# The softplus of a selective scan: its logarithm as one ScalarE operation

### What is the reference?

```
dt    = clip(softplus(low_rank @ W_dt2 + b_dt2), 1e-7, 1e6)   # per batch: 128 channels x 256 positions
decay = exp(dt * A[:, n])                                     # n = 0..15
h[t]  = decay[t] * h[t-1] + input[t]                          # the scan; then y = sum_n C[n] * h_n
softplus(z) = max(z, 0) + log(1 + exp(-|z|))
```

### Which lines change?

The four squares and five fused products go. In their place one ScalarE activation computes log(u + 1) in place on u, at the offset `SCAN_U` of each batch, and `scan_softplus` adds it. The constants of the polynomial go too.

```diff
-            def scan_squares(b, first):
+            def scan_logarithm(b):
                 act.wait_ge(sem("L2a_u"), 2 * b + 2)
-                if b:
-                    act.wait_ge(sem("L2a_series"), b)
-                for k in range(first, first + 2):
-                    nc.scalar.activation(squares[:, k, :], u_of(b), ACT.Square, bias=log_shift[:, k:k + 1], scale=LOG_SCALE)\
-                      .then_inc(sem("L2a_q"), 1)
+                nc.scalar.activation(u_of(b), u_of(b), ACT.Ln, bias=onesf[:, 0:1]).then_inc(sem("L2a_log"), 1)
...
                         scan_small_exponential(0)
-                        scan_squares(0, 0)
-                        scan_squares(0, 2)
+                        scan_logarithm(0)
...
                 decays(0)
-                scan_squares(1, 0)
-                scan_squares(1, 2)
+                scan_logarithm(1)
                 decays(1)
...
-                    if (b := due(t, SCAN_RATIO, 4)) is not None and b >= 2:
-                        scan_squares(b, 2)
                     if (b := due(t, SCAN_U, 4)) is not None:
-                        scan_squares(b, 0)
+                        scan_logarithm(b)
...
-            def scan_series(b, first, last):
-
-                for i in range(first, last):
-                    if i == 0:
-                        dve.wait_ge(sem("L2a_u"), 2 * b + 2)
-                        ins = nc.vector.scalar_tensor_tensor(series, u_of(b), LOG_ROOT, u_of(b), ALU.subtract, ALU.mult)
-                    else:
-                        dve.wait_ge(sem("L2a_q"), 4 * b + i)
-                        ins = nc.vector.scalar_tensor_tensor(series, squares[:, i - 1, :], LOG_PARTS[i - 1][1], series,
-                                                             ALU.add, ALU.mult)
...
             def scan_softplus(b):
-                dve.wait_ge(sem("L2a_series"), b + 1)
+                dve.wait_ge(sem("L2a_log"), b + 1)
...
-                line.step(nc.vector.scalar_tensor_tensor(z_of(b), z_of(b), 0.0, series, ALU.max, ALU.subtract))
+                line.step(nc.vector.scalar_tensor_tensor(z_of(b), z_of(b), 0.0, u_of(b), ALU.max, ALU.add))
...
-                    if t == -1:
-                        scan_series(1, 0, 3)
...
-                    if (b := due(t, SCAN_RATIO, 4)) is not None and b >= 2:
-                        scan_series(b, 0, 3)
-                    if b := due(t, SCAN_SERIES, 4):
-                        scan_series(b, 3, 5)
```

More of the change, by code:

```diff
@@ L221 @@
 W_X_AT, W_V_AT, W_Y_AT, W_LAST = -5, -4, 4, 5
-SCAN_X, SCAN_PROJECT, SCAN_STEP_SIZE, SCAN_U, SCAN_RATIO, SCAN_SERIES, SCAN_DT = -9, -8, -7, -6, -5, -4, -3
+SCAN_X, SCAN_PROJECT, SCAN_STEP_SIZE, SCAN_U, SCAN_DT = -9, -8, -7, -6, -3
 SCAN_START, SCAN_CROSS, SCAN_Y, SCAN_OUT, SCAN_STATS, SCAN_DONE = -2, 2, 4, 6, 7, 8
@@ L230 @@
 STAGES = ORDER
-LOG_ROOT, LOG_SCALE = 2.4194707425046156, 0.48723226089924426
-LOG_PARTS = ((-0.9918850628266984, 0.2904928761906005), (-0.5069436691520021, 0.7378365641687619),
-             (0.07727219974878878, 0.686452519544989), (0.5119895265136734, 0.20871187744273326))
 TURNED = [s for s in ORDER if s in ATTNS and ATTNS[s].turned_scores]
@@ L541, in z_of @@
             return OT[:, 6 + b % 2, :]
-        low_rank, series = OT[64:128, 4, :], xs[:, :, :].rearrange("p j c -> p (j c)")
+        low_rank = OT[64:128, 4, :]
         crossed, summed_x = (XB[:, k, :, :].rearrange("p j d -> p (j d)") for k in range(2))
@@ L559, in u_of @@
             return (OT[:, 5, :], KT[:, 6, :])[b % 2]
-        diag, most, log_shift = KT[:, 7, 0:P], KT[:, 7, P:P + 1], KT[:, 7, P + 1:P + 5]
-        squares = masks[:, :].rearrange("p (k c) -> p k c", k=4)
+        diag, most = KT[:, 7, 0:P], KT[:, 7, P:P + 1]
         inverse_rest, inverse_parts = On[0:64, 0, 0:P], On[0:64, 0, P:2 * P]
@@ L2558, in scan_small_exponential @@
                 if b >= 2:
-                    act.wait_ge(sem("L2a_series"), b - 1)
                     act.wait_ge(sem("L2a_dt"), b - 1)
@@ L3431, in scan_constants @@
                 line.did(nc.vector.memset(most, 1e6))
-                for k in range(4):
-                    line.did(nc.vector.memset(log_shift[:, k:k + 1], LOG_PARTS[k][0]))
                 line.did(nc.vector.memset(crossed[:, S - 1:S], 0.0))
@@ L3503, in L1f @@
                         scan_sized(0)
-                    elif b == 5:
-                        scan_series(0, 0, 3)
                     elif b == 6:
-                        scan_series(0, 3, 5)
                         scan_softplus(0)
```

### What did one profiled run look like?

One profiled execution on the slowest core, in us unless ns is written; L12 is line 12 of the kernel. 1 busy time (PEld: TensorE's weight loads), 2 busy tenths in 40 slices (PEclk: granted clock), 3 DMA queues, 4 the chain that ended last, 5 costly groups with the idle time before them and its releaser, 6 DMA issues.

```text
span 1726.8 us, 34149 instructions
## 1 busy us (share of the span) xinstructions
PE 1509.5 (87%) x12661; PEld 1083.3 (63%) x12661; DVE 1231.5 (71%) x2790; ACT 997.9 (58%) x2035; POOL 594.2 (34%) x800
## 2 busy tenths in 40 slices
PE   6588878789998898789999899998889999989975
PEld 5344436678787555567788667665549984755542
DVE  1688864697776798447888577758844448659888
ACT  4499943367666577356766255547754443157765
POOL 2455535578887021342222223220001111511223
PEclk9799979899999999989999999999988999799985
DMA  3200121200000000000000100000000000000000
GB/s 134 112 14 13 38 93 37 63 10 2 1 1 1 2 2 2 8 14 25 1 1 1 59 2 2 2 13 2 2 2 1 1 10 1 1 19 2 2 1 25
DMA packets 14788, 31.08 MB, mean 18 GB/s; under 512 B 1537, under 2 KB 10017, under 8 KB 13857
## 3 DMA queue, kind: packets, MB, share of 16 engines
q1 hardware_dynamic: 13602, 26.81, 4.5%
q0 software_dynamic: 1024, 2.10, 0.4%
HBM read 22.60 MB, written 6.29 MB: 17 GB/s over the span
## 4 chain that ended last, share of the span: by engine, by line
PE 49%; DVE 13%; POOL 13%; issue 12%; ACT 11%; DMA 1%; SPq 0%; POOLq 0%; DVEq 0%; ACTq 0%
PE PS L1488 5%; PE PS L1541 4%; POOL big L866 4%; ACT big L2361 4%; PE PS L1813 3%; DVE negmax L2938 3%; PE PS L1802 3%; POOL big L854 3%; PE PS L1891 3%; ACT big L2339 2%; PE PS L1989 2%; PE PS L1563 2%; POOL big L862 2%; PE PS L1391 2%; PE PS L1467 2%
## 5 line engine op out<-in xcount | busy, mean ns | idle before, releaser
L2339 ACT ACTIVATE big<-PS 128x1024 f32<-128x1024 f32 (+1 forms) x256 | 249.3, 974 | 157.4 <-PE PS L1495 156.9
L2938 DVE TENSOR_REDUCE negmax<-PS 128x4 f32<-128x1024 f32 x192 | 234.8, 1223 | 57.6 <-PE PS L1488 52.9
L1488 PE MATMUL PS<-KS,QS 32*128 32x256 f32 (+1 forms) x1152 | 133.4, 316 | 33.5 <-DVE negmax L2938 21.0
L1488 PEld LDWEIGHTS PS<-KS,QS 32*128 32x128 f32 x1152 | 87.3, 186 | 106.7 <-ACT big L2339 76.1
L740 POOL TENSOR_TENSOR rstd<-veps,mhalf 128x2 f32<-128x2 f32 x72 | 51.4, 714 | 249.5 <-DVE veps L2812 240.0
L1495 PE MATMUL PS<-QS,KS 32*128 32x256 f32 (+1 forms) x1152 | 133.8, 319 | 1.4 <-ACT big L2339 1.4
L1541 PE MATMUL PS<-big,V 128*32 128x256 f32 (+1 forms) x2048 | 133.6, 379 | 0.3 <-DVE V L3030 0.3
L766 POOL TENSOR_TENSOR res<-resb,XB 128x256 f32<-128x256 f32 x24 | 17.4, 727 | 254.7 <-ACT resb L2425 254.7
L2957 DVE SCALAR_TENSOR_TENSOR QT<-PS,wint 128x1024 f32<-128x1024 f32 x64 | 77.3, 1220 | 17.7 <-PE PS L1433 17.0
L808 POOL TENSOR_SCALAR KT<-QT 128x1024 f32<-128x1024 f32 x64 | 66.6, 1040 | 66.5 <-DVE QT L2957 63.3
L1495 PEld LDWEIGHTS PS<-QS,KS 32*128 32x128 f32 x1152 | 84.7, 187 | 5.5 <-issue 3.7
(11 more groups left out here) (498 smaller groups left out, 4086.4 us busy)
## 6 DMA issues: line engine op xcount, KB each, us to landing
W<-in_wpack SPq DMA_DIRECT2D x1, 4180.0 KB, 14.0
W<-in_wpack SPq DMA_DIRECT2D x1, 2560.0 KB, 8.7
W<-in_wpack SPq DMA_DIRECT2D x1, 2449.5 KB, 9.3
y_rows<-one_more SPq DMA_DIRECT2D x1, 2048.0 KB, 9.4
masks<-in_mask SPq DMA_DIRECT2D x8, 256.0 KB, 2.9
x_rows<-x_tok SPq DMA_DIRECT2D x16, 128.0 KB, 2.0
W<-in_wpack SPq DMA_DIRECT2D x1, 1538.0 KB, 6.4
x_tok<-in_x SPq DMA_DIRECT2D x1, 1024.0 KB, 4.8
```

Of the source, the lines that this page charges most:

```text
L1488: mm = nc.tensor.matmul(PS[:, MAXB[half], o], QS[r, bm % 2, tm, j * P:(j + 1) * P], KS[r, bm % 2, tm, k], start=not a.causal, stop=last)
L2339: nc.scalar.activation(PX[:, T % 2, 2 * p:2 * p + 2, 0:cols], PS[:, exp_banks(g)[0]:exp_banks(g)[0] + 2, 0:cols], ACT.Exp, scale=a.scale). ...
L2938: ins = nc.vector.tensor_reduce(negmax[:, h:h + 2, :].rearrange("p h j -> p (h j)"), banks.rearrange("p h (j k) -> p (h j) k", j=2), AX.X, ...
```

### How long did it take before?

| what | us |
|---|---|
| median of 3 runs | 1720.66 |
| the profiled execution's own time | 1728.67 |
| its span | 1726.8 |
| mean granted TensorE clock | 0.942 |
| TensorE / VectorE / ScalarE / GpSimd busy in the span | 1509.5 / 1231.5 / 997.9 / 594.2 |
| first and last start of the 32 scans (line 3524) | 775.2 and 952.7 |
| 825 to 850 us: TensorE / VectorE / ScalarE / GpSimd busy, clock | 23.89 / 21.79 / 18.61 / 6.49, 1.00 |
| 740 to 775 us: the same | 30.79 / 16.39 / 21.76 / 15.51, 0.88 |

### What happened to the run time?

The edit saved 0.82% of the run time.

| what | before | after |
|---|---|---|
| median of 20 runs, us | 1724.65 | 1706.52 |
| lowest and highest, us | 1709.70, 1733.23 | 1699.18, 1718.33 |
| profiled span, us | 1726.8 | 1701.9 |
| mean granted TensorE clock | 0.942 | 0.955 |

The ratio is 0.9918 with a 95% interval of 0.9895 to 0.9941: faster by 0.8%, about 14.1 us of 1724.65 us. The ratios in this document compare the fast runs of two kernels as a whole and are not the quotients of the medians, which here lie 18.1 us apart.

A forecast was written before the change was run, and what follows sets the result against it. TensorE was taken to bound the scan stage; about 7.7 us from its waits for VectorE's scan and 1 to 2 us from batch 0's part in the stage before made 9 us, so 1712 us, between 1701 and 1727 us.

The forecast's parts named there:

- The wait in the tight step: Scan stage, once per batch: without two VectorE products the scan starts about 1.2 us earlier, covering TensorE's 1.11 us wait; about 7.7 us.
- The three products of the other step: Scan stage, VectorE: three removed products per batch lie where TensorE runs without a gap, so they bring nothing.
- ScalarE's table loads end in its idle time: Scan stage: if exponential and logarithm share no table, two more loads per batch, 2.56 us; ScalarE's idle time holds the increase.
- The way to the slower side: Scan stage: second load delays decays for VectorE's next scan, reaching TensorE; 20 us less 7.7 us, 1733 us; chance 0.08 (slower by over 1%).
- 1 to 2 us in the stage before: Stage before the scan, batch 0: four squares, 1.71 us, leave ScalarE ahead of a Silu, a 0.42 us logarithm enters.

### Why was the prediction right in its mechanism and short in its size?

The prediction was faster by about 9 us, 1712 us, counted from a median of 1720.66 us over 3 runs. Measured was a ratio of 0.9918 (0.9895 to 0.9941), a gain of 14.1 us (10.2 to 18.1 us); the medians of 20 runs were 1724.65 and 1706.52 us. The direction and the cause were right, and the size was too small. The main cause of the gain: two of VectorE's five products stood ahead of the step sizes and the scan in the one step of each batch where TensorE waits for that scan (the tight step). Without them TensorE's waits for the scan fell from 9.1 to 2.4 us in sum. Putting only these two back, unused, made the profiled scan stage 175.4 us long instead of 165.7 us (177.5 us before the change) and the ratio 0.996 (0.9924 to 0.9997).

- **The wait in the tight step, 7 batches x 1.1 us = 7.7 us.** Right in place, slightly too high in size: TensorE's waits for the scan fell from 9.1 to 2.4 us, by 6.7 us. A rest of some 0.2 us per batch stays. The prediction took the scan to start 1.2 us earlier, the length of the two products; it starts only 0.9 us earlier, since the first operation of the step sizes went from 0.42 to 0.76 us.
- **The clock: missing from the sum.** This is the term that failed: it was put at nothing without a reason. The prediction priced a wait at its own length. In the kernel before, two of the chunks behind these waits ran for 2.90 and 3.48 us instead of 2.02 us, and the granted clock over the scans was 0.97; after the change it was 1.00 and no chunk was slow. The matmuls in the two places cost 4.8 us. 6.7 + 4.8 = 11.5 us accounts for nearly all of the stage's 11.85 us in the two profiled executions. That a wait can cause it was shown with six extra products ahead of the scan in the tight step, which made TensorE wait up to 3.1 us per batch: the clock over the scans fell to 0.91, and with matmuls that nobody needs in those waits it was 1.00 and the stage 10.1 us shorter, at the same VectorE work. How much of the timed 14.1 us is clock varies from one execution to the next, since the slow chunks don't follow each wait: they came after 2 of 8 in the profiled execution of the kernel before, and after 2 of 8 with the two products put back. An estimate: the shorter waits, 6.7 us, and the stage before, 2.75 us, make 9.5 us; the timed gain is 10.2 to 18.1 us, which leaves about 1 to 9 us for the clock in the scan stage.
- **The three products of the other step bring nothing.** Right: put back, they kept VectorE busy for 7 us more, and the stage took 165.80 us instead of 165.67 us.
- **ScalarE's table loads end in its idle time.** Right, and the loads did come, 15 of 1.28 us, since the logarithm and the exponential don't share a loaded table here. With a square in place of the logarithm and no such loads, the stage took 165.67 us, the same. The way to the slower side, in which the second load delays VectorE's scan, happened in its first half: VectorE's scan waited for ScalarE behind the loads, 2.50 us in one batch and 0.7 us in five. It cost nothing since TensorE was not waiting for that scan. The Trainium skill, "ScalarE: Activation LUTs", section "Table sets: the hidden batching unit", says that one set holds both functions and one load is enough for the pair; this trace shows a load ahead of each, so for this kernel the measurement decides. It doesn't show whether such a set could have been loaded. Its section "What ACT_TABLE_LOAD costs" gives 1283 ns for the load, which the trace shows too, and a drain of some 1380 ns on top, which it doesn't: the logarithm starts 0.01 us behind its load, and the load 0.03 us behind the instruction before it.
- **1 to 2 us in the stage before.** Too low: the stage L1f shrank by 2.75 us, and not by ScalarE's four squares, as the prediction had it: there the logarithm and its load took 1.81 us in the place of the squares' 1.71 us (timeline of after, ScalarE). TensorE there waited 4.21 us for a VectorE product behind two products of batch 0's series, and 3.13 us without them; the matmuls behind the longer wait were slower as well. With batch 0's five products put back the wait was 4.21 us again and the stage 70.20 us long, against 67.85 us with the change and 70.60 us before it. The prediction had looked at ScalarE there and not at VectorE.

```profile
739.46 1.28 ACT L2563 ACT_TABLE_LOAD   x1
740.76 0.51 ACT L2563 ACTIVATE OT<-OT,onesf 128x256 f32<-128x256 f32 x1
```

### What carries over to other kernels?

Price a removed instruction by the step it stands in: two products of 0.44 us per batch cost 9.8 us of one profiled stage over seven batches, more than their length, where TensorE waited behind them, and three products in another step cost nothing. Where the engine that waits is TensorE, read the matmuls behind the wait and the granted clock of the stretch, and add what they lose to the wait's length. Extra instructions on an engine with idle time (here 19 us of table loads) cost nothing in this kernel, because the wait that they caused stopped at an engine that isn't the bottleneck; look where such a wait ends before you count it.

### What did the runs show of the hardware?

- A wait of only 1.1 us, once in 23 us of otherwise unbroken matmuls, was followed by a lower granted clock, though not each time: in the kernel before the 16 matmuls behind it took 3.48 us at 881 us and 2.02 us at 858 us. With six extra VectorE products ahead of the scan the wait was 2.9 to 3.1 us in six batches, and the 16 matmuls behind it took 2.67 to 3.75 us each time; behind the seventh wait, 2.64 us, they took 2.02 us. Eight matmuls at 789 us of the kernel before ran at a granted clock of 0.50 and took 3.78 us instead of 1.99 us. The Trainium skill, "TensorE: Matmul & The Clock Gate", section "What's actually happening", names two levels, 1.2 and 2.4 GHz; the 0.50 agrees with that.
- Useless matmuls in a wait can pay: with six extra VectorE products ahead of the scan in each batch, 22 matmuls (bf16, 128 x 256) in each of the seven waits that this made brought the timed ratio to the kernel before from 1.0162 (1.0107 to 1.0217) to 1.0034 (1.0006 to 1.0061). It wasn't tried on the changed kernel, whose waits are 2.4 us in sum.
- One ScalarE activation with Ln over 128 x 256 took 0.51 us with its bias from memory, about as long as the Square with a bias from memory that it replaces (0.51 us each).
